# Fetching dt and dt*x as two 256 KB transfers per tile instead of one of 512 KB, in a fused SSM and mixture-of-experts kernel

**Trace summary.** How to read it: one execution, slowest core, us unless ns; L and a number is a source line. 1 busy time by engine, 2 the same in 40 slices (tenths; PEclk the granted TensorE clock), 3 DMA queues, 4 the chain that set the end, 5 groups by cost and what they waited for, 6 DMA issues and landing times. The chain is left out here.

```text
span 703.9 us, 9394 instructions
## 1 busy us (share of the span) xinstructions
PE 560.0 (80%) x2448; PEld 272.9 (39%) x2448; DVE 534.5 (76%) x883; ACT 444.3 (63%) x870; POOL 443.8 (63%) x404
## 2 busy tenths in 40 slices
PE   1654654199999889989968989898998895899697
PEld 0212111043554345435542545243543452355364
DVE  3018778989999997999588989789798979886300
ACT  2434643458787867787557867686768775376254
POOL 0016456556897688768666879477875887578123
PEclk9966857598999899999989999889999998699799
DMA  6059999999999999999999999999999999792000
GB/s 203 0 138 242 235 245 253 253 250 249 275 287 268 217 259 281 264 223 254 258 231 229 224 257 250 238 244 251 251 242 249 257 267 283 217 231 61 15 1 16
DMA packets 56888, 152.50 MB, mean 217 GB/s; under 512 B 5806, under 2 KB 19270, under 8 KB 56838
## 3 DMA queue, kind: packets, MB, share of 16 engines
q1 hardware_dynamic: 56838, 151.96, 88.0%
HBM read 141.46 MB, written 10.49 MB: 216 GB/s over the span
## 5 line engine op out<-in xcount | busy, mean ns | idle before, releaser
L399 POOL TENSOR_TENSOR prod<-state,cmat 128x512 f32<-128x512 f32 x256 | 322.8, 1275 | 130.0 <-DVE state L763 100.0
L467 ACT ACTIVATE rows<-rows,neg_a 128x512 f32<-128x512 f32 x256 | 178.6, 720 | 94.5 <-DMA rows<-spread 87.9
L744 DVE TENSOR_TENSOR ps_dr<-rows,ps_ab 128x512 f32<-128x512 f32 x256 | 173.7, 679 | 29.5 <-DMA rows<-spread 13.0
L763 DVE TENSOR_TENSOR_SCAN state<-rows,carry,ps_dr 128x512 f32<-128x512 f32 x128 | 162.7, 1272 | 9.1 <-ACT rows L467 7.7
L763 DVE TENSOR_TENSOR_SCAN state<-rows,ps_dr 128x512 f32<-128x512 f32 x128 | 155.0, 1211 | 12.6 <-ACT rows L467 11.5
L656 PE MATMUL ps_c<-xn2T,w 128*128 128x512 f32 x224 | 129.4, 662 | 16.6 <-ACT hid L503 16.5
L675 PEld LDWEIGHTS ps_c<-w,hid 128*128 128x128 f32 x896 | 113.4, 194 | 36.1 <-issue 36.1
L675 PE MATMUL ps_c<-w,hid 128*128 128x128 f32 x896 | 124.3, 284 | 0.0
L503 ACT ACTIVATE hid<-ps_c,b 128x512 f32<-128x512 f32 x112 | 77.0, 688 | 50.0 <-PE ps_c L656 49.7
L598 PE MATMUL ps_y<-prod,cst 128*32 128x512 f32 x512 | 79.0, 693 | 7.3 <-POOL prod L399 7.3
L442 POOL TENSOR_TENSOR acc<-scaled,acc 128x512 f32<-128x512 f32 x56 | 71.3, 1273 | 19.1 <-ACT scaled L513 17.2
(11 more groups left out here) (102 smaller groups left out, 485.2 us busy)
## 6 DMA issues: line engine op xcount, KB each, us to landing
rows<-spread SPq DMA_DIRECT2D x256, 512.0 KB, 10.0
spread<-val SPq DMA_DIRECT2D x32, 256.0 KB, 9.7
xt<-x_in SPq DMA_DIRECT2D x8, 256.0 KB, 6.2
xres<-x_in SPq DMA_DIRECT2D x8, 256.0 KB, 9.3
block_out<-acc SPq DMA_DIRECT2D x8, 256.0 KB, 2.4
w<-w_in SPq DMA_DIRECT2D x1, 1024.0 KB
cw_b<-conv_w_in SPq DMA_DIRECT2D x1, 512.0 KB, 4.0
cst<-consts_in SPq DMA_DIRECT2D x1, 158.0 KB, 2.6
```

Of the source, the lines that this page charges most:

```text
L399: pool.tensor_tensor(prod[:, n_mod(i), :], state[:, n_mod(i), :], cmat[:, par, :], ALU.mult).then_inc(s_pr, 1)
L467: act.activation(rows[:, i % AHEAD, 0, :], rows[:, i % AHEAD, 0, :], ACT.Exp, scale=neg_a[:, d:d + 1]).then_inc(s_de, 1)
L744: dve.tensor_tensor(ps_dr[i % DRB][:, :], rows[:, i % AHEAD, 1, :], ps_ab[par][:, :], ALU.mult).then_inc(s_dr, 1)
L763: dve.tensor_tensor_scan(state[:, n_mod(i), :], rows[:, i % AHEAD, 0, :], ps_dr[i % DRB][:, :], initial, ALU.mult, ALU.add).then_inc(s_h, 1)
```

**Starting point.**

| | before |
|---|---|
| median of 3 runs | 707.83 us |
| profiled execution, its time | 705.66 us |
| profiled execution, span | 703.9 us |
| TensorE busy | 560.0 us (80%) |
| VectorE busy | 534.5 us (76%) |
| ScalarE busy | 444.3 us (63%) |
| GpSimd busy | 443.8 us (63%) |
| DMA, bytes moved | 152.50 MB, mean 217 GB/s |
| DMA, packets | 56888 |

**Reference program.**

```python
# x: (4, 1024, 128) float32; 8 heads of 16, d_inner 32 a head, d_state 16, conv of 4 taps
xz  = einsum('blhd,hde->blhe', layernorm(x) by heads, W_in);  xin, z = halves of xz
xc  = silu(conv_b + causal conv of xin along l)
dtr, Bm, Cm = parts of einsum('blhd,hde->blhe', xc, W_xp)
dt  = softplus(einsum('blhr,hrd->blhd', dtr, W_dt) + b_dt);   A = -exp(A_log)
# scan over the 1024 positions, for each head, each of 32 channels, each of 16 states:
hstate = exp(dt_t * A) * hstate + (dt_t * x_t) * B_t
y_t    = sum over the states of hstate * C_t
y   = (y + Dp * xc) * silu(z)
x   = x + einsum('blhe,hed->blhd', y, W_out)
# mixture of experts on layernorm(x): 8 experts, top 2, hidden 256, every expert computed
x   = x + sum over e of gates[e] * (relu(xn @ W1[e] + b1[e]) @ W2[e] + b2[e])
```

**Modification.** The scratch in DRAM and the ring in SBUF get the dimension of dt and dt*x outermost instead of innermost but one. A fetch of 128 partitions x 4 KB becomes two of 128 partitions x 2 KB, each with its own semaphore: ScalarE waits for the dt half, VectorE's `drives` for the dt*x half. SyncE issues dt first, after the scan of 8 tiles before, and then dt*x, after the `drives` of 8 tiles before. The bytes moved are the same.

```diff
-        rows = sb("rows", [P, AHEAD, 2, TOK])
-        spread = nc.dram_tensor("spread", [2, NT, P, 2, TOK], F32, kind="Internal").ap()
+        rows = sb("rows", [P, 2, AHEAD, TOK])
+        spread = nc.dram_tensor("spread", [2, 2, NT, P, TOK], F32, kind="Internal").ap()
...
-        s_ld = [sem(f"rows_{r}") for r in range(AHEAD)]
+        s_ld = [[sem(f"{name}_rows_{r}") for r in range(AHEAD)] for name in ("dt", "dx")]
...
-                sp.dma_start(spread[par, T, :, w, :], val[:, w, T, :]).then_inc(s_wr[w][T], 16)
+                sp.dma_start(spread[par, w, T, :, :], val[:, w, T, :]).then_inc(s_wr[w][T], 16)
...
-                if i % DT == 0:
-                    if not isinstance(c, int):
-                        sp.compute_val(n - AHEAD + 1)
-                    for w in range(2):
+                for w, used in ((0, s_h), (1, s_dr)):
+                    if i % DT == 0:
+                        if not isinstance(c, int):
+                            sp.compute_val(n - AHEAD + 1)
                         sp.wait_ge(s_wr[w][T], 16 * (c + 1))
-                nonneg(sp, s_h, n - AHEAD + 1)
-                sp.dma_start(rows[:, i % AHEAD, :, :], spread[par, T, r:r + H, :, :].partition_broadcast(N)
-                             ).then_inc(s_ld[i % AHEAD], 16)
+                    nonneg(sp, used, n - AHEAD + 1)
+                    sp.dma_start(rows[:, w, i % AHEAD, :], spread[par, w, T, r:r + H, :].partition_broadcast(N)
+                                 ).then_inc(s_ld[w][i % AHEAD], 16)
...
-                act.wait_ge(s_ld[i % AHEAD], fetched(c, i))
-                act.activation(rows[:, i % AHEAD, 0, :], rows[:, i % AHEAD, 0, :], ACT.Exp,
+                act.wait_ge(s_ld[0][i % AHEAD], fetched(c, i))
+                act.activation(rows[:, 0, i % AHEAD, :], rows[:, 0, i % AHEAD, :], ACT.Exp,
                                scale=neg_a[:, d:d + 1]).then_inc(s_de, 1)
...
-                dve.wait_ge(s_ld[i % AHEAD], fetched(c, i))
+                dve.wait_ge(s_ld[1][i % AHEAD], fetched(c, i))
...
-                dve.tensor_tensor(ps_dr[i % DRB][:, :], rows[:, i % AHEAD, 1, :], ps_ab[par][:, :],
+                dve.tensor_tensor(ps_dr[i % DRB][:, :], rows[:, 1, i % AHEAD, :], ps_ab[par][:, :],
...
-                dve.tensor_tensor_scan(state[:, n_mod(i), :], rows[:, i % AHEAD, 0, :], ps_dr[i % DRB][:, :],
+                dve.tensor_tensor_scan(state[:, n_mod(i), :], rows[:, 0, i % AHEAD, :], ps_dr[i % DRB][:, :],
```

**Outcome.** New time over old: 0.9623, so faster.

The changed kernel takes 680.92 us (median of 4 runs, 677.1 to 683.66) against 706.88 us for the kernel before, measured again beside it. The ratio is 0.9623, with a 95% interval of 0.9567 to 0.9679: about 26 us less. Times are medians of all runs of a kernel, while ratios leave out the runs that lie more than 1.5% above the fastest of their kernel.

A forecast was written before the change was run, and what follows sets the result against it. The prediction took the fetches, with DMA engines full, and VectorE to bound the kernel in turn. From 708 us it added 9 for smaller packets and took off 5 for earlier decays: 712 us, range 693 to 738 us.

The forecast's parts named there:

- What bounds the kernel: While the 256 fetches run, 44.3 to 629.7 us, the fetches with full DMA engines and VectorE bound it in turn.
- The cost of smaller packets: In the fetches, 8 more packets per engine and tile at 5 to 8 ns each; +7 to +11 us shows.
- The first loads: Loads in runs of 512 bytes to 4 KB reached 282 GB/s; 29 ns is the bound on a packet's fixed part.
- The earlier start of the decays: ScalarE need not wait for the dt*x half, which lands about 1 us later; 5 us taken back.
- The way to the other side: Free 2 KB packets and earlier decays take a tenth off ScalarE's 87.9 us wait, giving 698 us; chance of faster 0.35.
- SyncE's issue: The second issue per tile, 515 ns, brings SyncE to 1.03 us of 2.29 us, so issuing doesn't set the pace.

**Why the prediction was wrong.**

The forecast was 712 us in a range of 693 to 738 us, slower by 5 us; measured were 680.92 us, 26 us faster (ratio 0.9623, interval 0.9567 to 0.9679).

**The main cause.** Before the change the DMA engines were full (share 1.04 to 1.05 of the windows) with packets that took far longer than they need to, because each of a tile's 8 rows is read from DRAM by 16 partitions, over and over in a full queue. A 4 KB packet of the fetch took 268 ns in the mean. With every partition reading a row of its own, the bytes and packets unchanged, it took 198 ns, and the kernel 670.53 us. Dividing the tile over two transfers relieves part of this: the packets of the changed kernel take 124 ns per 2 KB, 248 ns per 4 KB, and in the 60 us from 60 on the engines move 298 GB/s where they moved 243. With only the fetch split in two and the layouts of before, the kernel took 677.49 us (ratio 0.9634), the whole gain. With rows of their own, the split kernel took 673.12 us and the unsplit one 670.53 us: where nothing is shared, the split gains nothing. That the division acts on the shared reads is shown; how it does so is not.

**What bounds the kernel: right.** The prediction said that the fetches, with full DMA engines, and VectorE bound it in turn. When the fetches got cheaper, the time fell, and with a row for each partition it stopped falling near 670 us, where the DMA share in 60 to 120 us is down to 0.84 and VectorE is busy 54 of 60 us.

**The cost of smaller packets: wrong, and the step that decided.** The prediction added 5 to 8 ns for each of 8 more packets per engine and tile, +9 us in all, and put any relief of the transport at nothing. The measured change goes the other way: two packets of 2 KB take 20 ns less than one of 4 KB did. The evidence lay in the two stretches of the profile that I worked from. The first loads moved 282 GB/s at a share of 0.94, and the fetches, all in packets of 4 KB, only 234 GB/s at 1.04. I read the first loads as runs of 512 bytes to 4 KB; the packet records of those 5 us have no packet of 512 bytes but 890 of 1 KB, with 65% of the bytes, and the 1,024 packets of 1 KB in the whole execution took 52 ns in the mean, 208 ns per 4 KB. So even packets of 1 KB cost less per byte than the fetches. I took the first loads as a bound on what small packets may cost, and didn't ask why large packets were slower than small ones. Size wasn't what made them slow, and I blamed it again after the result, when I held 2 KB packets to be the cause. That fell when the fetch was divided by even and odd partitions, packets still 4 KB: they took 227 ns and the kernel 678.38 us (ratio 0.9642).

**The earlier start of the decays: right in kind, its size uncertain.** I took 5 us back for it. With the changed kernel made to wait for both halves, two runs took 680.39 and 682.06 us and two took 690.98 and 692.12 us: 4 us above the split kernel on the same chip (677.49 us) by the faster pair, 9 us by the median of all four. With dt*x fetched first the time was 688.68 us (ratio 0.9806 against 0.9623), about 13 us more than with dt first. So the early start and the order are worth some 4 to 13 us of the 26 with these packets, and cheaper transport the larger part. The two overlap and don't add up: the division by even and odd partitions has no early start and gains as much, with packets that are cheaper still.

**The way to the other side.** The prediction's strongest case for a faster kernel named 698 us (its own terms, 707.8 less 8.8 us, give 699), with packets of 2 KB that cost nothing extra. The direction was that one, but its reason, no extra cost, is not what happened; the cost per byte fell, and ScalarE's wait for rows lost 51.7 of its 87.9 us, not a tenth. The chance of 0.35 for faster thus stood on another mechanism than the one that was at work.

**SyncE's issue: right.** Twice as many issues, at 588 ns in the median, didn't set the pace. SyncE's wait for the scans before it may issue fell from 338.8 to 175.3 us and is still there; before and after:

```profile
SPq L356 <- DVE state L763: 338.8, 210, 8.2
SPq L356 <- DVE state L763: 175.3, 190, 7.7
```

**The layout.** The separate regions for dt and dt*x in DRAM and in the ring have no measurable part: the ratio is 0.9634 without them, 0.9623 with them.

**The size of a transfer.** Transfers of 256 KB were faster here than those of 512 KB, by 26 us; where the rows are not shared, both sizes gave the same time within half a per cent. The Trainium skill, page "DMA: Bandwidth & Descriptors", section Bandwidth, advises to batch transfers to 1 MiB or more, from a table of transfers issued from GpSimd. These fetches are issued from SyncE and queue behind one another; for them the measurement decides.

**What stays open.** Why two transfers of half a tile read the shared rows more cheaply than one is not settled. With each group of 8 partitions set off by one row (23 rows a tile), packets took 264 ns and the kernel 696.51 us, so it doesn't look like a matter of engines taking the same row in the same step; but the records don't say which row a packet read. It isn't a second completion for each tile: with a tiny transfer behind each fetch the ratio was 0.9974.

Nor is a shared row dear in every case. The load of the convolution weights, at 3.8 to 6.6 us of the kernel before, is 128 packets of 4 KB that all read one row, and they took 159 ns in the median and 213 in the mean, among the packets of other loads. In the fetch itself the first 40 packets took 156 or 159 ns, and only from the third tile on was the mean 290. With two transfers of 64 partitions, which half of the DMA engines served, the median was 162 ns with the rows still shared. So it takes more than sharing. How long the queue has been full and how many engines read at once may both have a part; neither was varied alone. Nor was it tried whether the number of rows or the range of addresses counts, between the 23 rows that gave 264 ns and the 128 that gave 198.

**What to carry to other kernels.**

When DMA engines are full, compare their GB/s with what the same kernel reaches in other stretches. If large packets move fewer bytes than small ones do, ask what they read: a broadcast that fetches a few DRAM rows many times can run far below the rate of the same bytes from distinct rows. Dividing such a fetch over two transfers, with the half that is needed first in front and its own semaphore, is cheap to try. Then look at the DMA share: with a broadcast of 8 outermost it was 0.54 here and the kernel slower, with one of 16 all engines took part.

**What the runs showed of the hardware.**

- With as many bytes read from 8 shared rows or from 128 distinct ones, a 4 KB packet of this kernel's queued fetches took 268 or 198 ns in the mean (271 or 159 ns in the median), at 234 or 405 GB/s from 50 to 60 us.
- The slow reads of shared rows built up: the first 40 packets took 156 or 159 ns, and those from the third tile on 290 ns in the mean.
- Two transfers of 64 partitions whose source had a broadcast of 8 outermost used half of the DMA engines (share 0.54) and took 926.46 us against 703.44 us before; with the broadcast of 16 outermost, and every second partition, all engines worked and the kernel took 678.38 us.
- Where rows aren't shared, 2 KB and 4 KB packets cost the same per byte: 197 and 198 ns per 4 KB in the mean.
